# A two-stage sequence kernel: the quantised projection stage works on values not yet scaled by the global maximum, and its first batches are prepared earlier

**Trace summary.** One profiled execution on the slowest core, in us unless ns is written; L12 is line 12 of the kernel. 1 busy time (PEld: TensorE's weight loads), 2 busy tenths in 40 slices (PEclk: granted clock), 3 DMA queues, 4 the chain that ended last, 5 costly groups with the idle time before them and its releaser, 6 DMA issues. The chain is left out here.

```text
span 1318.7 us, 20435 instructions
## 1 busy us (share of the span) xinstructions
PE 1228.3 (93%) x6029; PEld 1016.4 (77%) x6029; DVE 1271.5 (96%) x2080; ACT 927.7 (70%) x1516; POOL 549.3 (42%) x520
## 2 busy tenths in 40 slices
PE   3899999999999999999999999999999999746676
PEld 2678888888888888888888888888888888646676
DVE  6989999999999999999999999999999998789998
ACT  5667777777777777777777777777777776556575
POOL 1233443344344444344443344433443433435486
PEclk8999999999999999999999999999999999978799
DMA  6212112111222212222222121121222110326686
GB/s 172 68 34 63 57 57 63 61 61 61 61 61 62 64 48 64 64 64 64 64 64 64 49 63 60 52 63 61 61 61 61 46 48 33 108 96 198 193 275 204
DMA packets 104291, 104.54 MB, mean 79 GB/s; under 512 B 12352, under 2 KB 95296, under 8 KB 104256
## 3 DMA queue, kind: packets, MB, share of 16 engines
q1 hardware_dynamic: 104256, 104.13, 25.8%
HBM read 54.15 MB, written 33.69 MB: 67 GB/s over the span
## 5 line engine op out<-in xcount | busy, mean ns | idle before, releaser
L1176 POOL TENSOR_TENSOR h_lo<-temps,h_hi 128x512 fp32r<-128x512 f32 x128 | 216.8, 1704 | 229.1 <-ACT h_hi L590 229.1
L1184 POOL TENSOR_TENSOR z_lo<-z_buf,z_hi 128x512 fp32r<-128x512 f32 x64 | 82.0, 1301 | 225.8 <-ACT z_hi L657 225.8
L863 DVE TENSOR_TENSOR_SCAN temps<-temps 128x512 f32<-128x512 f32 x128 | 165.5, 1293 | 0.1
L883 DVE TENSOR_TENSOR_SCAN temps<-temps 128x512 f32<-128x512 f32 x128 | 154.9, 1210 | 0.0
L582 ACT ACTIVATE temps<-temps 128x512 f32<-128x512 f32 x128 | 80.7, 630 | 64.2 <-DVE temps L863 61.3
L576 ACT ACTIVATE temps<-temps 128x512 f32<-128x512 f32 x128 | 76.9, 626 | 64.2 <-DVE temps L838 64.0
L358 PE MATMUL hidden_banks<-xs_hi,dl_hi 128*128 128x512 f32 x256 | 101.9, 398 | 12.5 <-DVE xs_lo L939 10.9
L1162 POOL TENSOR_SCALAR x_tmp<-x_mv 128x4 f32<-128x4 f32 x32 | 27.5, 859 | 200.5 <-DVE x_mv L979 200.5
L424 PE MATMUL misc_banks<-h_hi,C_hi 128*128 128x512 f32 x256 | 103.3, 404 | 3.5 <-POOL h_lo L1176 3.0
L590 ACT ACTIVATE h_hi<-temps 128x512 fp32r<-128x512 f32 x128 | 77.0, 624 | 36.3 <-DVE temps L883 36.3
L358 PE MATMUL hidden_banks<-xs_hi,A_hi 128*128 128x512 f32 x256 | 101.7, 397 | 0.0
(11 more groups left out here) (166 smaller groups left out, 3855.1 us busy)
## 6 DMA issues: line engine op xcount, KB each, us to landing
x_scratch<-x SPq DMA_DIRECT2D x32, 516.0 KB, 2.7
x_in<-x SPq DMA_DIRECT2D x128, 128.0 KB, 2.6
x_res<-x SPq DMA_DIRECT2D x32, 512.0 KB, 3.4
xn<-x_in SPq DMA_DIRECT2D x496, 32.0 KB, 1.9
temps<-x_scratch SPq DMA_DIRECT2D x16, 516.0 KB, 4.6
x<-x_scratch SPq DMA_DIRECT2D x8, 516.0 KB, 4.5
out<-xn SPq DMA_DIRECT2D x8, 512.0 KB, 3.2
out<-x_res SPq DMA_DIRECT2D x8, 512.0 KB, 3.2
```

Of the source, the lines that this page charges most:

```text
L863: dve.tensor_tensor_scan(out=cumul[:, j % 2, :], data0=delta[:, j % 2, :], data1=delta[:, j % 2, :], initial=0.0, op0=ALU.add, op1=ALU.byp ...
L883: dve.tensor_tensor_scan(out=hsum[:, j % 2, :], data0=gated[:, j % 2, :], data1=gated[:, j % 2, :], initial=0.0, op0=ALU.add, op1=ALU.bypa ...
L1176: pool.tensor_tensor(h_lo[:, r, j, :], hsum[:, j % 2, :], h_hi[:, r, j, :].bitcast(F32), ALU.subtract).then_inc(g_hlo, 1)
L1184: pool.tensor_tensor(z_lo[:, m, :], z_buf[:, m, :], z_hi[:, m, :].bitcast(F32), ALU.subtract).then_inc(g_zlo, 1)
```

**Timings so far.**

| what | value |
|---|---|
| median of three runs | 1318.76 us (1317.92 to 1323.07) |
| profiled execution, its own time | 1320.69 us |
| span of the profiled execution | 1318.7 us |
| TensorE busy over the span | 1228.3 us (93%) |
| VectorE (DVE) busy over the span | 1271.5 us (96%) |
| ScalarE (ACT) busy over the span | 927.7 us (70%) |
| GpSimd (POOL) busy over the span | 549.3 us (42%) |
| gamma ready (the last small VectorE operation of the chain) | 1169.4 us from the start |
| first clip of the projection stage | 1170.2 us from the start |
| last 149 us of the span | the projection stage, 32 batches |
| ScalarE moving 128x512 out of PSUM (line 743) | 772 to 775 ns each |
| ScalarE making the high part, 128x512 (line 752) | 622 ns each |
| mean granted TensorE clock, 1170 to 1180 us / 1200 to 1230 us / 1260 to 1290 us | 0.55 / 0.83 / 1.00 of full speed |

**Task.**

```python
def _layernorm(x, axis=-1, eps=1e-05): ...

# attention-like layer; x is 32 x 512 x 256, the hidden width is 512
x = _lin(x, w1)
x = _depthwise_conv(x, conv_w, conv_b)
x = silu(x)
x_delta = softplus(_lin(x, dl_w, dl_b))
A_bar = exp(-x_delta * _lin(x, A_w, A_b))
h = cumsum(_lin(x, B_w, B_b) * cumprod(A_bar, axis=1), axis=1)
ssm_out = _lin(h, C_w, C_b) + _lin(x, D_w, D_b)
z = ssm_out * silu(_lin(ssm_out, w2))
out = ssm_out + _lin(z, w3)

# quantised layer, on x1 = x + out
xn = (x - mu) * rsqrt(var + LN_EPS) * ln_gamma + ln_beta
beta = mean(abs(weight))
w_q = clip(round(weight / (beta + EPS)), -1.0, 1.0)
gamma = max(abs(xn))                       # over the whole tensor
xq = clip(xn * QB / gamma, -QB + EPS, QB - EPS)
y = einsum('bsd,du->bsu', xq, w_q) * (gamma * beta / QB)

x = x + _L0_attn_ref(_layernorm(x), ...)
x = x + _L0_ffn_ref(_layernorm(x), ...)
```

**Modification.**

- The values stay unscaled up to the clip: (normalised x ln_gamma + ln_beta) leaves PSUM without gamma, the clip uses bounds of +-CLIP x gamma / 128 held in two columns, and the last step multiplies by beta alone.
- Batches are taken in another order (0 to 5, then 30 and 31, then 6 to 29). Batches 30 and 31 stay in SBUF, without a store to the scratch tensor and a load; the normalised last batch is used as it lies.
- ScalarE does all four tiles of the normalisation. The move out of PSUM is done by VectorE, for 8 batches of the 32 by ScalarE.
- In the drain, ScalarE normalises batches 0 and 1 in step 32 and 2 and 3 in step 33, TensorE transposes 0 and 1 in step 33 ahead of the last gate product, and VectorE moves 0 and 1 out of PSUM in step 33 after the last s_lo. Batches 2, 3 (ScalarE) and the transposes of 2, 3 and 4 follow around the chain for gamma.
- x1 has 12 slots instead of 8, the result is written over x1 in its slot and stored from there; high and low parts have four slots instead of two; values before the clip have five slots instead of four.
- On TensorE the projection of a batch comes ahead of the transposes of a batch six later. The loops of the projection stage are written out.

```diff
...
@@ -140,16 +143,27 @@
         raw_ffn = s_buf
-        R1 = 8
-        x1_extra = sb("x1_extra", [P, TT, XW])
-        x1_in = [temps[:, k * TT * XW:(k + 1) * TT * XW].rearrange("p (t d) -> p t d", t=TT) for k in range(4)]
-        x1_in += [x1_extra[:, :, :], x1[:, 0, :, :], x1[:, 1, :, :],
-                  runs[:, 0:TT * XW].rearrange("p (t d) -> p t d", t=TT)]
+        R1 = 12
+        KEPT = 6
+        def batch_at(s):
+            return s if s < KEPT else B - 2 + s - KEPT if s < KEPT + 2 else s - 2
+        def rows(flat):
+            return flat.rearrange("p (t d) -> p t d", t=TT)
+        x1_extra = sb("x1_extra", [P, TT * XW])
+        x1_in = [rows(x1_extra[:, :]), rows(xn_row[:, :])]
+        x1_in += [rows(temps[:, k * TT * XW:(k + 1) * TT * XW]) for k in range(4)]
+        x1_in += [x1[:, 0, :, :], x1[:, 1, :, :], rows(x_res_row[:, :])]
+        x1_in += [rows(runs[:, k * TT * XW:(k + 1) * TT * XW]) for k in range(2)] + [rows(x1n_row[:, :])]
         xn2 = x_in
-        xc = [z_buf, gate, s_buf, xs]
-        q_hi, q_lo = xs_hi, xs_lo
-        y_out = [xn[:, :, :], x_res[:, :, :], x1n[:, :, :],
-                 runs[:, TT * XW:TT * XW + TT * D].rearrange("p (t d) -> p t d", t=TT)]
+        xc = [xs, temps[:, 4 * TT * XW:].rearrange("p (r l) -> p r l", r=CD), z_buf, gate, s_buf]
+        NV = len(xc)
+        q_hi = [xs_hi[:, 0, :, :], xs_hi[:, 1, :, :], s_hi, z_hi]
+        q_lo = [xs_lo[:, 0, :, :], xs_lo[:, 1, :, :], s_lo, z_lo]
+        NQ = len(q_hi)
         hb = ctx.enter_context(nc.psum_tensor("hidden_banks", [P, 6, L], F32))
...
@@ -240,16 +254,25 @@
                 between()
             step(B + 3, 1)
...
+        EVAC_ON_ACT = [2, 3] + list(range(7, B - 3, 4))
+        def wait_evacuated(eng, s, c):
+            if s < 0:
+                return
+            before = sum(e < s for e in EVAC_ON_ACT)
+            if s in EVAC_ON_ACT:
+                eng.wait_ge(q_evac_a, CD * before + c + 1)
+            else:
+                eng.wait_ge(q_evac_v, CD * (s - before) + c + 1)
+        def wait_loaded(eng, s):
+            if not KEPT <= s < KEPT + 2:
+                eng.wait_ge(d_x1[s % R1], 16 * (s // R1 + 1) if s % R1 not in (KEPT, KEPT + 1) else 16 * (s // R1))
+        def outside(s):
+            return not 0 <= s < B
         block = ctx.enter_context(nc.Block())
...
@@ -293,8 +316,21 @@
                 wait(sp, v_x1, 2 * n)
                 sp.dma_start(x_res[:, :, :], x_plain[bass.ds(n, 1)].rearrange("o p t d -> (o p) t d")).then_inc(d_res, 16)
+            def load_x1(s):
+                n, r = batch_at(s), s % R1
+                if s >= R1:
+                    sp.wait_ge(d_out[r], 16 * (s // R1))
+                sp.wait_ge(d_store[n % 2], nth(n, n % 2, 2))
+                sp.dma_start(x1_in[r].rearrange("p t d -> p (t d)"),
+                             scratch[bass.ds(n, 1)].rearrange("o p f -> (o p) f")).then_inc(d_x1[r], 16)
+            def store(s):
+                n, r = batch_at(s), s % R1
+                sp.wait_ge(q_fin, 2 * s + 2)
+                sp.dma_start(out_v[bass.ds(n, 1)].rearrange("o p t d -> (o p) t d"), x1_in[r][:, :, 0:D]).then_inc(d_out[r], 16)
             def store_x1(n, r):
-                if absent(n):
+                if absent(n) or (isinstance(n, int) and n >= B - 2):
                     return
                 sp.wait_ge(g_x1stat, n + 1)
                 sp.dma_start(scratch[bass.ds(n, 1)].rearrange("o p f -> (o p) f"),
...
@@ -311,38 +347,28 @@
             step(-1, 1)
             for t in range(B + 2):
                 step(t, t % 2)
...
+                if last(t):
+                    load_x1(0)
+                    sp.wait_ge(v_xnlo, CD * B)
+                    load_x1(1)
             sp.wait_ge(g_hlo, HD * B)
             sp.wait_ge(a_hhi, HD * B)
...
+            for s in range(2, KEPT):
+                load_x1(s)
+            sp.wait_ge(v_x1, 2 * B)
+            load_x1(8)
             sp.wait_ge(v_reduced, 2)
...
+            load_x1(9)
+            load_x1(10)
+            sp.wait_ge(q_T, CD * (KEPT + 2))
+            load_x1(11)
+            for s in range(B):
+                store(s)
+                if s >= 1 and s + R1 - 1 < B:
+                    load_x1(s + R1 - 1)
+            for r in range(R1):
+                sp.wait_ge(d_out[r], 16 * len(range(r, B, R1)))
         @block.tensor
...
@@ -482,6 +508,10 @@
                 state_product(t - 2, u, 1)
                 hidden_product(t - 1, 1 - u, 3, DL)
                 hidden_product(t - 1, 1 - u, 2, A)
+                if last(t - 2):
+                    pe.wait_ge(v_gated, HD * B)
+                    transposes(0)
+                    transposes(1)
                 gate_product(t - 2, 0)
                 gate_product(t - 2, 1)
                 hidden_product(t - 1, 1 - u, 1, B_)
...
@@ -500,54 +530,50 @@
                 pe.wait_ge(v_init, 1)
                 pe.matmul(hb[:, 5, 0:1], ones[:, :], scal[:, 0:1], start=True, stop=True).then_inc(p_small, 1)
...
+            def y_bank(s, half):
+                return hb[:, 4 + half, :] if s % 2 == 0 else mb[:, half, :]
+            def transposes(s):
+                if outside(s):
+                    return
+                src = x1n if s == KEPT + 1 else xn2[:, s % 2, :, :]
+                if s == KEPT + 1:
+                    pe.wait_ge(a_x1n_last, TT)
+                else:
+                    pe.wait_ge(q_norm, s + 1 if s < KEPT + 1 else s)
                 for c in range(CD):
+                    wait_evacuated(pe, s - 2, c)
                     for i in range(TT):
-                        done = pe.transpose(hb[:, 2 * r + c, i * P:(i + 1) * P], xn2[:, r, i, c * P:(c + 1) * P], ident[:, :])
+                        done = pe.transpose(hb[:, 2 * (s % 2) + c, i * P:(i + 1) * P], src[:, i, c * P:(c + 1) * P], ident[:, :])
                     done.then_inc(q_T, 1)
-            def projection(n, r):
-                if absent(n):
-                    return
-                pe.wait_ge(q_lo_s, CD * n + CD)
-                wait(pe, q_fin, 2 * (n - 1))
+            def projection(s):
+                if outside(s):
+                    return
+                pe.wait_ge(q_lo_s, CD * s + CD)
+                wait(pe, q_fin, 2 * (s - 1))
                 for i in range(TT):
-                    acc = y_bank(r, i // 2)[:, (i % 2) * D:(i % 2 + 1) * D]
+                    acc = y_bank(s, i // 2)[:, (i % 2) * D:(i % 2 + 1) * D]
                     tok = slice(i * P, (i + 1) * P)
                     for k in range(CD):
-                        pe.matmul(acc, q_hi[:, r, k, tok], wq[:, k, :], start=(k == 0), stop=False)
-                        done = pe.matmul(acc, q_lo[:, r, k, tok], wq[:, k, :], start=False, stop=(k == CD - 1))
+                        pe.matmul(acc, q_hi[s % NQ][:, k, tok], wq[:, k, :], start=(k == 0), stop=False)
+                        done = pe.matmul(acc, q_lo[s % NQ][:, k, tok], wq[:, k, :], start=False, stop=(k == CD - 1))
                     if i % 2 == 1:
                         done.then_inc(q_y, 1)
-
-            pe.wait_ge(v_gated, HD * B)
-            for n in range(2):
-                transposes(n, n)
+            run_steps(step, pe)
+            transposes(2)
+            transposes(3)
             pe.wait_ge(v_chain, 1)
             pe.transpose(hb[0:1, 4, 0:P], scal[:, 1:2], ident[:, :]).then_inc(p_small, 1)
             pe.wait_ge(v_chain, 2)
             pe.matmul(hb[:, 5, 0:1], ones[0:1, :], scal[0:1, 2:3], start=True, stop=True).then_inc(p_small, 1)
...
+            transposes(4)
+            pe.wait_ge(v_chain, 4)
+            for s in range(B + 1):
+                projection(s - 1)
+                transposes(s + 5)
         @block.scalar
...
@@ -669,6 +695,40 @@
                         done.then_inc(a_x1n_last, 1)
                 if not last(n):
                     done.then_inc(a_x1n, 1)
+            def normalise(s):
+                if outside(s) or s == KEPT + 1:
+                    return
+                wait_loaded(act, s)
+                wait(act, q_T, CD * (s - 1))
+                src = x1_in[s % R1]
+                for i in range(TT):
+                    done = act.activation(xn2[:, s % 2, i, :], src[:, i, 0:D], ACT.Identity, scale=src[:, i, D:D + 1],
+                                          bias=src[:, i, D + 1:D + 2])
+                done.then_inc(q_norm, 1)
+            def evacuate(s):
+                if outside(s) or s not in EVAC_ON_ACT:
+                    return
+                for c in range(CD):
+                    act.wait_ge(q_T, CD * s + c + 1)
+                    if s >= NV:
+                        act.wait_ge(q_lo_s, CD * (s - NV) + c + 1)
+                    else:
+                        act.wait_ge(v_z, CD * B)
+                        act.wait_ge(g_zlo, CD * B)
+                    act.activation(xc[s % NV][:, c, :], hb[:, 2 * (s % 2) + c, :], ACT.Identity, scale=col("ln_gamma", c),
```

(136 more changed lines are left out.)

25 lines of the change are left out of this document (3 added, 22 removed).

**Predicted.** VectorE was taken to bound the projection stage, narrowly, with 118 us of work and about 124 us with fill and last store. Sum: 1318.8 - 25 (stage) + 2 (drain) = 1296 us, range 1286 to 1308.

**Outcome.** New time over old: 0.9868, so faster.

The kernel after takes 1299.99 us (median of four runs, 1298.69 to 1301.08), the kernel before 1318.34 us (1316.49 to 1323.07, four runs). The ratio is 0.9868, with an interval from 0.9829 to 0.9908: faster by 18.3 us. The kernel before varies more than the kernel after: in 39 further runs beside the experiments it took 1305.4 to 1322.2 us, with medians of 1311.7, 1316.5 and 1317.3 us in three groups. Against these the gain is 12 to 17 us; the kernel after was not run again beside them.

What follows compares the result with a forecast made beforehand.

Steps and rivals of the forecast that it cites:

- The stage, by VectorE's work: Projection stage, last 149 us: VectorE sets the pace, 118 us of work after the change, stage 25 us shorter.
- Taking the normalisations off VectorE: Projection stage: VectorE loses three normalisations a batch at 719 ns and gains moves out of PSUM at 0.72 us.
- never waits long: Projection stage before the change: VectorE hardly waits, so its work of 4.9 us a batch explains the 4.67 us seen.
- The price of a clip: Projection stage, VectorE: two clips a batch, 684 ns at most each, taken as 0.6 us, so 1.2 us a batch.
- The final adds and the moves: Projection stage, VectorE: two final adds 1.5 us a batch; two moves out of PSUM 1.44 us, for 22 batches.
- The transfers: Projection stage: at 3.7 us a batch they need 280 GB/s, against 273 at a share of 0.87; they just fit.
- The fill: Start of the projection stage: first final add 6 or 7 us after gamma, against 12 before.
- The drain: Before gamma: four VectorE moves, 2.9 us, and TensorE's sixteen transposes delay it; shorter chain returns 1 us; net 2 us later.
- The way to a slower kernel: Projection stage: GpSimd's denser subtractions stretch clips over 1.5 us, transfers at 205 GB/s, 5.1 us a batch: 1335 us; chance 0.03.

**Why the prediction was right, and what its sum did not see.**

**The main cause.** In the kernel before, TensorE's list had the transposes of a batch ahead of the projection of another. TensorE stood in front of the transposes for 33.6 us in all until VectorE had normalised their input; in the turn looked at, a projection that was ready at 1237.3 us began at 1241.7 us. The final adds came late and in groups, three batches took 16.1 us in place of 11.6, and the granted clock fell to 0.66 to 0.96. With the projection put ahead of the transposes and nothing else changed, the kernel before took 1307.6 us (1305.0 to 1308.7) in place of 1317.3 us (1305.8 to 1322.2): 9.7 us less by the medians, 2 to 11 us by the interval. With the old order put back, the kernel after took 1333.6 in place of 1300.0 us. Waiting in front of transposes is not itself the loss: the kernel after still does so for 20.8 us, but for 1.4 us at the longest, against 4.0, and inside its stage VectorE finds the projections done.

The profiled executions show what the order brings and what the rest does, in us:

| part of the stage | before | before, order turned | after |
|---|---|---|---|
| gamma ready to the first final add | 11.9 | 12.4 | 7.5 |
| first final add to the end of the last | 134.0 | 117.3 | 115.8 |
| from there to the end | 3.4 | 3.4 | 3.7 |

Of the 18.2 us gained between the first and the last final add, 16.7 come with the order alone. (The profiled execution of the kernel before, 1320.7 us, is near the top of its range of 1305 to 1323 us, so the 16.7 us are more than the order brings on average.) What the rest of the change adds is the earlier first final add, 4.9 us, and 1.5 us between the first and the last: a batch takes 3.84 us against 3.90. The medians put the rest at 7.6 us (1307.6 to 1300.0).

Moving the normalisations to ScalarE brought VectorE so little pace because the clips became dearer. With the order turned in the kernel before, VectorE's normalisations, clips and final adds took 59.0, 24.4 and 44.8 us, 128.2 in sum, and no clip was stretched by a subtraction of GpSimd (the normalisations were); in the kernel after the moves, clips and final adds take 33.4, 48.9 and 44.9 us, 127.3 in sum. With these dearer clips the move is needed all the same: with the normalisations dealt back to VectorE and all moves out of PSUM to ScalarE, the kernel after took 1313.2 us, 13.2 us more, at 4.4 us a batch. How the 4.9 us of the earlier start divide between the batches prepared in the drain, the unscaled values and the two batches kept in SBUF was not tried one by one.

**The stage, by VectorE's work: right in size, in part by luck.** The prediction took VectorE as the limit, at 4.67 us a batch before and 118 us of work after, and forecast a stage 25 us shorter. It became 22.3 us shorter, and VectorE is indeed the engine without a gap, from 1180 to 1290 us. But the 4.67 us were a mean over a rhythm of 5.4 us and one of 3.86 us, and the kernel after, at 3.84 us, is no faster than the even part of the kernel before. Taking the normalisations off VectorE, the reason given for the shorter stage, was thus not by itself what shortened it; the order on TensorE was, and nothing in the prediction spoke of it. That VectorE "never waits long" was true of its idle time and said nothing: its busy time held the waits for GpSimd.

**The price of a clip: the mis-sized term.** It was put at 0.6 us and 38.4 us in all; it measured 0.76 us and 48.9 us, 10.5 us too little. The stage came out only 3 us above its forecast of 124 us all the same, as the instructions of VectorE overlap by 6.3 us in sum (121.0 us busy), which the prediction's sum left out. Two things are in the price. A clip whose bounds are two columns takes 0.53 us at its shortest, where one with constants took 0.41. And a clip that meets GpSimd's subtraction takes 1.5 us: with the subtraction cut to 64 columns all clips took 0.53 to 0.55 us and the kernel 1287.2 us. The collisions are the part that costs; constants as bounds gave back only 1.9 us by the medians (1298.1 us), as the clips then ran into the subtractions earlier. The Trainium skill, SBUF — State Buffer, section "SBUF: two separate sides", says that VectorE's two-port instructions and GpSimd share a pair of ports under an exclusive lock, held for the whole instruction. By that rule, the trace agrees: the final adds and the moves, which read PSUM, stayed at 0.74 and 0.80 us beside the subtractions, and the clips, from SBUF to SBUF, went from 0.53 to 1.5 us.

**The final adds and the moves** were put at 1.5 us and 1.44 us a pair. They take 1.40 and 1.51, so 44.9 and 33.4 us in all against 47.6 and 31.7: these errors largely cancel.

**The transfers: they fit, as forecast.** 280 GB/s at a share of 0.87 were forecast as just enough, and the stage ran at 280 and 273 GB/s with 0.87 and 0.86. VectorE never waited for one.

**The fill.** The first final add was forecast 6 or 7 us after gamma and came 7.5 us after it, against 12 before.

**The drain: right.** Four moves of 2.9 us ahead of the gating product were forecast to cost 2 us net. The product started 2.87 us later, counted from VectorE's last low part of the first stage (s_lo), and gamma came 2.0 us later. With the moves behind the products gamma came 2.7 us earlier, counted in the same way, and the kernel took 1296.6 us; TensorE's transposes in the drain, which stayed, thus cost nothing that shows.

**The way to a slower kernel** named in the prediction, transfers at 205 GB/s and clips above 1.5 us, did not come. A slower kernel was near all the same, by another way: the old order on TensorE with the rest of the change takes 1333.6 us.

**What to carry to other kernels.**

An engine that works through a fixed list waits at its head: put what is ready and wanted soonest (here the projection) ahead of what waits for another engine (the transposes), and look in the waits for an engine that stands in front of work nobody needs yet. Before pricing a stage by the mean pace of its limiting engine, look at that engine's timeline for two or three batches: an uneven rhythm there is gain that has nothing to do with the work. When one kind of instruction is taken off an engine, ask which others will then meet the second engine that it used to meet. And put work for later into a drain only where the engine is idle, not ahead of the last value that all wait for.

**What the runs showed of the hardware that was not expected.**

- VectorE's busy time holds its wait for GpSimd. The same clip is 0.53 us or up to 1.5 us long by whether a subtraction of GpSimd runs, and a saving of 0.12 us in each clip shortened the kernel by 1.9 us at most, instead of the 7.7 that 64 clips would give.
- A clip of 128x512 with its bounds in columns takes 0.53 us, with constants 0.41 us.
- The kernel before has a wide spread from run to run, 1305.8 to 1322.2 us in 19 runs beside each other, and its mean granted clock goes with it: 0.986 in the fastest, 0.975 in the slowest. With the order on TensorE turned the spread is 1305.0 to 1308.7 us, with clocks of 0.983 to 0.988. The fastest executions of the two are alike; no execution of the kernel before near 1306 us was profiled, so whether those run evenly is not known. Uneven work on TensorE and a lower clock come together; whether the clock helps to keep the rhythm uneven was not tried.
